# A decoder layer on one core: order of the MLP's squares, root, residual and last down product

### What does this kernel compute?

```python
# inside the first layer: mixer, then MLP
residual = hidden_states
h = rmsnorm(hidden_states, norm_w)
h = mamba2_mixer(h, ...)                 # ends in rmsnorm(y * silu(z)) and a projection
h = residual + h
residual = h
h = rmsnorm(h, post_norm_w)
h = silu(h @ gate_w.T) * (h @ up_w.T)    # 256 -> 688
h = h @ down_w.T                         # 688 -> 256
return residual + h
# whole layer
x = layernorm(x + attn(x))
x = layernorm(x + xattn(x, ctx, ctx))
gate, up = x @ wg.T, x @ wu.T            # 256 -> 768, weights dequantized from integers
x = layernorm(x + (silu(gate) * up) @ wd.T)
```

### What does the change do?

- Scan, GpSimd: `gated_rms(0)` goes ahead of a `spread_decay`, and `mlp_in_rstd(0)` and `gated_rms(1)` change places, one step apart.
- GpSimd in the MLP: the root of the next block comes first in each block, and `down_low_part` goes from the front to a place between the low parts of pairs 0 and 1 of block 0.
- ScalarE in the MLP: the squares of the next block come directly behind the silus of pairs 0 and 1, ahead of the casts, which wait in blocks 1 to 3 for the whole down product of the block before; in block 0 the drain of the last mixer tile and the cast of the down weights come later.
- VectorE: the residual sum (`stream + hs`) leaves `mixer_sum`, and is done behind the first `down_sum` of the block; in block 0 the norm comes one pair earlier.
- TensorE, `down_last` of both networks: the first pass has four pairs and begins one low part earlier, the second has two; the tiles' order in the first pass is 1, 2, 3, 0.

```diff
--- before.py
+++ after.py
@@ -614,14 +614,15 @@
                     n, tile = step_of(c, b)
                     if holds(n, 0, STATE_STEPS):
                         weigh_state(n, tile)
+                        if isinstance(n, int) and n == PREPARE - 2:
+                            gated_rms(0)
                         spread_decay(n + 2, step_of(c + 1, b)[1])
                     if holds(n, 0, TILES - 1):
                         skip_input(n + 1, step_after(c, b)[1])
-                    if isinstance(n, int) and n == PREPARE - 2:
-                        gated_rms(0)
                     if isinstance(n, int) and n == PREPARE + 1:
+                        mlp_in_rstd(0)
+                    if isinstance(n, int) and n == PREPARE + 2:
                         gated_rms(1)
-                        mlp_in_rstd(0)
             gated_rms(2)
             gated_rms(3)
 
@@ -660,11 +661,15 @@
                     .then_inc(ffn.low_ready, 1)
 
             assert len(ffn_splits) == BLOCKS - 1
-            down_low_part(mlp, mlp_down)
             for i in range(BLOCKS):
-                act_low_part(mlp, i, 0, MLP_FULL, MLP_REST), act_low_part(mlp, i, 1, MLP_FULL, MLP_REST)
                 if i + 1 < BLOCKS:
                     mlp_in_rstd(i + 1)
+                if i == 0:
+                    pool.wait_ge(mixed_filled, TILES)
+                act_low_part(mlp, i, 0, MLP_FULL, MLP_REST)
+                if i == 0:
+                    down_low_part(mlp, mlp_down)
+                act_low_part(mlp, i, 1, MLP_FULL, MLP_REST)
                 if i:
                     out_rstd(mlp, i - 1)
                 for m in range(2, PAIRS):
@@ -957,26 +962,23 @@
                     act_high_part(mlp, i, m, MLP_FULL, MLP_REST)
 
                 gate(0), gate(1)
+                if i + 1 < BLOCKS:
+                    square_hs(i + 1, range(BLOCK_TILES))
                 if i == 0:
+                    high(0)
                     drain_mixed(TILES - 1, TILES - 1)
+                    gate(2), high(1)
                     act_e.wait_ge(mlp_down_loaded, 16)
                     nc.scalar.copy(down_high[:, :, :], mlp_down).then_inc(mlp.down_high_ready, 1)
-                if i:
-                    high(0), high(1)
-                    if i + 1 < BLOCKS:
-                        square_hs(i + 1, range(BLOCK_TILES))
+                else:
                     if i == 2:
                         act_e.wait_ge(mlp.in_step, 5 * BLOCKS)
                         act_e.wait_ge(att_loaded, 32)
                         nc.scalar.copy(wq_high[:, :, :], wq).then_inc(wq_high_ready, 1)
                     act_e.wait_ge(ffn_dequantized, KD)
                     split_high(ffn, ffn_gu_high, ffn_gu, ffn_splits[i - 1])
-                    gate(2), gate(3)
-                else:
                     high(0), gate(2), high(1)
-                    square_hs(1, range(0, 2))
-                    gate(3)
-                    square_hs(1, range(2, BLOCK_TILES))
+                gate(3)
                 if i + 1 < BLOCKS:
                     hT_high(mlp, i + 1)
                 high(2), gate(4), high(3), gate(5), high(4), high(5)
@@ -1249,9 +1251,6 @@
                     tile = BLOCK_TILES * i + t
                     nc.vector.scalar_tensor_tensor(hs[:, t, :], mixed[:, tile, :], gated_rstd[:, bass.ds(tile, 1)],
                                                    stream[:, tile, :], ALU.mult, ALU.add).then_inc(mlp.in_step, 1)
-                dve.wait_ge(mlp.in_step, 5 * i + 4)
-                nc.vector.tensor_tensor(stream[:, tiles, :], stream[:, tiles, :], hs[:, :, :], ALU.add) \
-                    .then_inc(mlp.in_step, 1)
 
             def mixer_norm(i):
 
@@ -1402,8 +1401,8 @@
 
             dve.wait_ge(gated_rstd_ready, 3)
             dve.wait_ge(mixed_drained, TILES - 1)
-            mixer_sum(1)
-            hidden_mlp(0, 0), hidden_mlp(0, 1), hidden_mlp(0, 2), mixer_norm(1), hidden_mlp(0, 3)
+            mixer_sum(1), mixer_residual(1)
+            hidden_mlp(0, 0), hidden_mlp(0, 1), mixer_norm(1), hidden_mlp(0, 2), hidden_mlp(0, 3)
             split_hT_low(mlp, 1)
             hidden_mlp(0, 4), hidden_mlp(0, 5)
             for i in range(1, BLOCKS):
@@ -1414,6 +1413,8 @@
                     mixer_sum(i + 1)
                 for t in range(BLOCK_TILES):
                     down_sum(mlp, i - 1, t), down_stats(mlp, i - 1, t)
+                    if t == 0 and i + 1 < BLOCKS:
+                        mixer_residual(i + 1)
                     if t == BLOCK_TILES - 2 and i + 1 < BLOCKS:
                         mixer_norm(i + 1)
                 down_moments(mlp, i - 1)
@@ -1741,13 +1742,15 @@
             def down_last(p, i, full, rest):
 
                 pe.wait_ge(p.down_low_ready, 1)
-                pe.wait_ge(p.act_low_ready, PAIRS * i + PAIRS - 1)
+                pe.wait_ge(p.act_low_ready, PAIRS * i + PAIRS - 2)
                 pe.wait_ge(p.summed, BLOCK_TILES * i)
-                for t in range(BLOCK_TILES):
-                    down_tile(p, i, t, range(PAIRS - 1), full, rest, bank(LAST_BANKS[p is mlp][t], DIM))
+                for t in (1, 2, 3, 0):
+                    if p is mlp and t == 0:
+                        pe.wait_ge(p.act_ready, PAIRS * i + PAIRS - 1)
+                    down_tile(p, i, t, range(PAIRS - 2), full, rest, bank(LAST_BANKS[p is mlp][t], DIM))
                 pe.wait_ge(p.act_low_ready, PAIRS * i + PAIRS)
                 for t in range(BLOCK_TILES):
-                    down_tile(p, i, t, range(PAIRS - 1, PAIRS), full, rest, bank(LAST_BANKS[p is mlp][t], DIM)) \
+                    down_tile(p, i, t, range(PAIRS - 2, PAIRS), full, rest, bank(LAST_BANKS[p is mlp][t], DIM)) \
                         .then_inc(p.down_filled, 1)
 
             def gate_up(p, high, low, i, full, ms):
```

### What does the profiler show before the change?

One profiled execution on the slowest core, in us unless ns is written; L12 is line 12 of the kernel. 1 busy time (PEld: TensorE's weight loads), 2 busy tenths in 40 slices (PEclk: granted clock), 3 DMA queues, 4 the chain that ended last, 5 costly groups with the idle time before them and its releaser, 6 DMA issues.

```text
span 561.0 us, 9137 instructions
## 1 busy us (share of the span) xinstructions
PE 511.6 (91%) x3190; PEld 433.7 (77%) x3190; DVE 368.2 (66%) x652; ACT 268.6 (48%) x533; POOL 207.8 (37%) x199
## 2 busy tenths in 40 slices
PE   4879998799999899699899989799999899999994
PEld 3758886578877688587787887689989688888974
DVE  3798989657778798264828466668778455565333
ACT  4766767634554676424233223755555342324140
POOL 3250000467777782554427341200000024424161
PEclk9979999779999999799979989999999999999998
DMA  8710000000000006000000000000000000010111
GB/s 295 184 11 1 1 0 1 2 1 2 0 0 0 0 0 251 13 1 0 1 0 1 2 0 1 0 2 0 0 0 0 1 1 2 0 39 2 38 37 37
DMA packets 11882, 13.02 MB, mean 23 GB/s; under 512 B 5451, under 2 KB 10059, under 8 KB 11595
## 3 DMA queue, kind: packets, MB, share of 16 engines
q1 hardware_dynamic: 11850, 12.62, 7.0%
HBM read 10.35 MB, written 2.26 MB: 22 GB/s over the span
## 4 chain that ended last, share of the span: by engine, by line
PE 77%; DVE 9%; ACT 5%; issue 4%; POOL 3%; DMA 1%; SPq 0%; POOLq 0%; ACTq 0%; DVEq 0%
PE psum L1528 41%; PE psum L1729 12%; PE psum L1850 6%; PE psum L1678 4%; PE psum L1835 4%; DVE work L1150 2%; PE psum L1689 2%; PE psum L1862 2%; PE psum L1697 1%; PE psum L1567 1%; PE psum L1643 1%; DVE hs L1250 1%; DMA wide<-in_wv 1%; DVE hs L1260 1%; ACT wide L716 1%
## 5 line engine op out<-in xcount | busy, mean ns | idle before, releaser
L646 POOL TENSOR_TENSOR act_low<-mlp_work,act_high 128x512 fp32r<-128x512 f32 (+1 forms) x48 | 62.4, 1310 | 102.7 <-ACT act_high L939 102.5
L1371 DVE TENSOR_TENSOR mlp_work<-mlp_work,psum 128x512 f32<-128x512 f32 x44 | 29.7, 685 | 53.3 <-PE psum L1528 46.7
L939 ACT CAST act_high<-mlp_work 128x512 fp32r<-128x512 f32 (+1 forms) x48 | 29.3, 617 | 70.7 <-PE psum L1729 65.7
L1729 PE MATMUL psum<-down_high,act_high 128*128 128x256 f32 (+1 forms) x192 | 58.1, 303 | 5.5 <-issue 3.1
L1729 PE MATMUL psum<-down_low,act_high 128*128 128x256 f32 (+1 forms) x192 | 56.4, 294 | 0.0
L1729 PE MATMUL psum<-down_high,act_low 128*128 128x256 f32 (+1 forms) x192 | 55.6, 289 | 0.0
L931 ACT ACTIVATE mlp_work<-psum 128x512 f32<-128x512 f32 (+1 forms) x48 | 28.4, 595 | 48.0 <-PE psum L1528 47.8
L1150 DVE SCALAR_TENSOR_TENSOR work<-work,vec 128x512 f32<-128x512 f32 x72 | 50.3, 768 | 0.0
L1729 PEld LDWEIGHTS psum<-down_high,act_high 128*128 128x128 f32 (+1 forms) x192 | 37.8, 197 | 9.7 <-issue 4.3
L1729 PEld LDWEIGHTS psum<-down_low,act_high 128*128 128x128 f32 (+1 forms) x192 | 38.1, 198 | 0.2
L1729 PEld LDWEIGHTS psum<-down_high,act_low 128*128 128x128 f32 (+1 forms) x192 | 38.1, 198 | 0.0
(11 more groups left out here) (193 smaller groups left out, 1352.6 us busy)
## 6 DMA issues: line engine op xcount, KB each, us to landing
stream<-in_x SPq DMA_DIRECT2D x4, 512.0 KB, 8.4
late<-in_ffn_gu SPq DMA_DIRECT2D x1, 1536.0 KB, 8.8
out<-mlp_work SPq DMA_DIRECT2D x3, 512.0 KB, 2.9
mlp_gu<-in_mlp_gu SPq DMA_DIRECT2D x1, 1408.0 KB, 11.4
wide<-in_win SPq DMA_DIRECT2D x2, 512.0 KB, 6.8
late<-in_mlp_down SPq DMA_DIRECT2D x1, 768.0 KB, 4.6
late<-in_ffn_down SPq DMA_DIRECT2D x1, 768.0 KB, 10.3
wide<-in_wout SPq DMA_DIRECT2D x1, 512.0 KB, 8.6
```

The lines of the kernel that those rows point to most:

```text
L646: nc.gpsimd.tensor_tensor(act_low[0:rows, m, :], act[0:rows, m % 2, :], act_high[0:rows, m, :].bitcast(f32), ALU.subtract).then_inc(p.act_ ...
L939: nc.scalar.copy(act_high[0:rows, m, :], act[0:rows, m % 2, :]).then_inc(p.act_high_ready, 1)
L1371: nc.vector.tensor_tensor(act[:, m % 2, :], silu_gate[:, m % 2, :], bank(3 + 2 * (m % 2)), ALU.mult) \
L1729: last = nc.tensor.matmul(out, lhsT, rhs, start=ms[0] == 0 and k == 0, stop=ms[-1] == PAIRS - 1 and k == len(triples) - 1)
```

### How long did it take before?

| | |
|---|---|
| median of three runs | 562.13 us (559.55 to 563.55) |
| profiled execution, its own time | 562.78 us |
| span of its trace | 561.0 us |
| busy: TensorE, its weight loads, VectorE, ScalarE, GpSimd | 511.6, 433.7, 368.2, 268.6, 207.8 us |
| share of TensorE in the chain that ended last | 77% |
| granted TensorE clock, mean of the execution | 0.961 |
| granted clock, 252 to 266, 266 to 281, 281 to 295 us | 1.00, 1.00, 0.76 |

### What was predicted before the run?

TensorE sets the pace in the MLP; about 5.5, 4, 1.8 and 2.2 us sum to about 13.5 us, giving 548.5 us. Slower end 568 us; faster by over 1% 0.87, within 1% 0.10, slower 0.03.

### Did it help?

The edit saved 2.6% of the run time.

The changed kernel takes 548.18 us (median of four runs, 545.28 to 550.28) against 562.2 us; the ratio is 0.9736, with a 95% interval of 0.9702 to 0.9771. The prediction was 548.5 us. The profiled execution took 550.28 us; its span is 548.5 us, against 561.0 us, and its mean granted clock 0.967, against 0.961.

The account below looks back on a forecast made before the run.

Parts of the forecast that it names:

- Block 0: MLP, block 0: squares and root first remove TensorE's 5.1 us wait and some lowered clock; net about 5.5 us.
- the 1 to 2 us put on it: MLP, block 0: some 1 to 2 us of lowered clock behind the transposes' 5.1 us wait go too.
- the squares' end and the root's: MLP, block 0: squares end at about 222.7 us, root at 224, norm at 225.4, before TensorE finishes pairs 2 and 3.
- The price of the change: MLP, block 0: pair 1's late low part holds pair 5 and the next block by about 1 us.
- Blocks 1 and 2: MLP: norm waits (1.1 us), about 2 of 2.4 us for down sums and two 0.6 us gaps go; about 4 us.
- The last down products: MLP's begins one low part earlier, 1.8 us; feed-forward network loses a 1.23 us gap, first tile 1.1 us earlier, about 2.2.
- The scan's order: Scan: the changes in its order count as zero.
- The rest unchanged: Attention between the two networks: the prediction has no term for it in its sum of about 13.5 us.
- its three terms: MLP: block 0 about 5.5 us, blocks 1 and 2 about 4 us, last down product 1.8 us.
- The danger named: Slower end: clock falls more often with TensorE busier, pair 1's late low part costs several us; 568 us, slower 0.03.

### Why the time was right, and why its parts were not

**The main cause is TensorE's waits in the MLP and the lowered clock behind them, and the waits went as predicted in kind.** The squares and the root of the next block no longer stand in their engines' queues behind casts and low parts that wait for the down product. The 6.2 us in which TensorE waited for the normed block went to nothing, and the stretch of the MLP fell from 124.9 to 108.0 us. Of these 16.9 us, the waits that went come to 11.4 us by the trace and 0.7 us of new ones came; about 5 us more are the clock (1.7, 2.9 and 0.5 us, estimated below from how long the same products took), which fell to 0.5 at three of the waits before and is at 1.00 in the whole MLP after. Both moves are needed together: with the root put back on GpSimd behind the low parts the stretch was 120.3 us, with the squares put back on ScalarE behind the casts 123.6 us, and the whole kernel took 552.25 and 558.35 us against 548.7 us. What was left of the gain in these two, 4.6 and 1.3 us, is no more than what the residual sum and the last down product are worth (1.9 and 2.4 us when put back one by one). In an in-order queue the later of the two places decides.

**Block 0: predicted 5.5 us, measured 6.2.** TensorE's first gate product of block 1 came at 233.52 instead of 240.05 us, with the MLP's begin 0.3 us earlier. Besides the wait of 5.1 us, the lowered clock behind it went, at the 1 to 2 us put on it: the eight transposes and 24 products behind the wait took 7.1 us before, and 5.4 us after without the new waits. Of the steps, the squares' end and the root's were within 0.5 us of the forecast. The norm took 2.31 us instead of 1.23, with GpSimd's subtraction of a low part beside it. It cost nothing, for it was done 1.4 us before TensorE wanted it. The price of the change, pair 5 waiting for the late low part of pair 1, put at 1 us, was 0.5 us of wait.

**Blocks 1 and 2: predicted 4 us, measured 8.5, the term that was sized wrong.** TensorE's lead grew from 6.3 us at the first down product (239.22 against 245.49 us) to 14.8 us at the transposes ahead of the last down product (311.13 against 325.90 us). The waits of TensorE that went are 1.1 us for the norm, 2.2 us for the first down sum and two gaps of 0.6 us, 4.5 us together, close to the forecast. Of the rest 2.9 us are clock. Behind a wait of 1.5 us for the first down sum of block 2, 36 down products took 8.05 us at a granted clock of 0.55 (281 to 288 us) before, and 5.12 us at the full clock after (start, us, what). Before, with the window in which the last figure but two is the granted clock:

```profile
280.58 8.05 PE psum L1729 x36
```

```profile
281.00:288.00 7.00, 7.00 (x34) 6.33 (x33) 1.58 (x4) 0.00 (x0) 0.00 (x0) 0.55 0.00 0
```

After:

```profile
270.29 5.12 PE psum L1730 x36
```

The last 1.1 us were not traced to a place. The prediction had seen the lowered clock of this place (0.76 from 281 to 295 us), had read it as one without a long wait ahead, though the 1.5 us end right there, and so had counted it as a danger of a busier TensorE instead of as a cost of its waits.

**The last down products: predicted 1.8 and 2.2 us, measured 2.4 and 2.6.** Putting this part alone back lengthened the MLP by 2.4 us and the feed-forward network by 2.5. In the MLP the wait of 1.8 us went, and the 72 products behind it took 9.94 instead of 10.48 us.

**The scan's order, counted as nothing:** the MLP began 0.3 us earlier, less than the traces of the runs with the same scan differ among themselves (212.6 to 215.5 us). The new place of the down weights' cast and low part was not put back alone, so its worth is known only by the 0.5 us of wait that it brought.

**The rest unchanged: wrong.** The sum had no term for the attention between the two networks. The attention, which the change does not touch, became 7.2 us longer in one trace of the changed kernel and 4.7 us in another, at a granted clock of 0.5 for some 13 us at its begin. So the predicted sum of 548.5 us was met by luck: the MLP gave 5.6 us more than its three terms (16.9 against 11.3), and the attention took about as much back. Filling one wait of 1.3 us ahead of the fall of the clock with 12 transposes that nobody reads brought the attention to 107.5 us and the kernel to 540.91 us (ratio 0.9608, 0.9552 to 0.9663). In the stretches where it acts the change is worth about 19.5 us (16.9 and 2.6), and 14 us were left of them.

**What decides whether the clock falls there stays open.** The waits take part in it, as filling the last of them removes the fall, but they are not enough. With the residual sum put back in its old place, or with 1.7 us of useless transposes ahead of the last down product, the same waits came 2 us later, with the same busy time ahead of them, and in the one trace of each the clock held; the kernel was faster by it (543.02 and 543.88 us) in spite of the longer MLP. With the last down product put back, they came at the same time as in the changed kernel (the last one ended at 344.1 against 343.8 us), again with the same busy time ahead, and the lowered stretch was 3.4 us long instead of 13. So neither that busy time nor the time from the begin of the span decides alone; a moment counted from something else, or chance, would fit, and no run here tells them apart. The Trainium skill, "TensorE: Matmul & The Clock Gate", section "What's actually happening", says that the watch over TensorE's activity runs freely and does not start anew with a kernel. By that, executions of one kernel can differ, and in part they do: with the root put back, three of four took 551.1 to 553.18 us at a mean clock of 0.974 and one 558.47 us at 0.964. The fall at 345 us, however, is in both traces of the changed kernel, and its eight executions (545.28 to 550.28 us) all lie above the four with the wait filled (539.11 to 542.9 us).

**The danger named** (the clock falls more often with TensorE busier, and the late low part of pair 1 costs several us, 568 us) came true in one place only. In the MLP TensorE was busier, 107.1 of 108 us against 100.5 of the 110 us from 230 us on before, and the clock stayed at 1.00; in the attention it fell for longer. Over whole executions the mean clock shows no difference: 0.964 to 0.973 in those of the changed kernel, 0.961 to 0.973 in those of the kernel before.

### What carries over to other kernels?

Where a small result travels over several in-order engines (squares, root, norm, transposes), look in each engine's queue for what stands ahead of it and waits for something later; moving one link alone gives little, as with either the root or the squares put back 12.3 or 15.5 of 16.9 us were lost here. Count a wait of the matrix engine with the lowered clock behind it, not by its own length. And judge a part of a change by the stretch it acts on as well as by the whole time: three edits here that lengthened the MLP by 2 us did not slow the kernel, or sped it up, as the stretch of lowered clock behind it was shorter or absent in their traces.

### What did the runs show of the hardware?

- With no wait of TensorE over 1.3 us since the MLP's begin, its clock fell to half (0.5 of 2.4 GHz, its level of 1.2 GHz) and stayed there for some 13 us, although TensorE was busy in all of that time: 77 products in 14 us, against 139 at the full clock. The attention took 114.0 and 116.5 us in these traces, and 107.5 us without a lowered stretch. The Trainium skill, "TensorE: Matmul & The Clock Gate", section "A second HAM failure mode: psum-queue depth-cycling", tells of a kernel in which short idle times between groups of products make the clock swing. This trace agrees, as the fall was gone with the last of the waits filled.
- Twelve useless transposes in that wait, 1.5 us of TensorE, gave 7 to 8 us back (548.18 or 548.7 to 540.91 us).
- VectorE's scaling of a block (128x1024, two operands from SBUF) took 2.31 us with a subtraction on GpSimd beside it, and 1.21 or 1.22 us the three other times in that trace, with none beside it. With the squares put back, three of the four ran beside a subtraction, and took 2.28 us each. The Trainium skill, "GPSIMD Engine Reference", section "Specifications", says that GpSimd shares its ways into SBUF with VectorE, with contention where a VectorE instruction has two SBUF inputs. The 2.31 and 2.28 us agree.
